# A small conditioning network with its activations as the stationary operand, and stencil coefficients made two iterations later

**Trace summary.** The page is one execution under the profiler, slowest core; times in us unless marked ns, Lnnn a source line. Parts: engine busy times, 40 slices in busy tenths (PEclk is TensorE's granted clock), DMA queues, the critical chain, the costliest instruction groups (busy, mean ns, idle before and its releaser), DMA issues.

```text
span 2050.3 us, 42793 instructions
## 1 busy us (share of the span) xinstructions
PE 1932.4 (94%) x13144; PEld 1590.1 (78%) x13144; DVE 1422.6 (69%) x4517; ACT 1416.1 (69%) x3717; POOL 1462.9 (71%) x1194
## 2 busy tenths in 40 slices
PE   4699999999999999999999999999999999999985
PEld 4478888878888888888887887888878788788764
DVE  3776777777677767777777766876777777676542
ACT  1477767776777777776777677677777677767761
POOL 0556777787777788777778777778877777887763
PEclk9799999999999999999999999999999999999998
DMA  6243333333233433334333323343332433333330
GB/s 202 94 144 110 115 127 139 127 123 134 88 145 119 147 122 121 123 104 138 128 127 132 125 99 134 119 147 127 120 124 98 142 124 128 136 120 103 120 116 11
DMA packets 113031, 251.28 MB, mean 123 GB/s; under 512 B 19426, under 2 KB 83170, under 8 KB 96610
## 3 DMA queue, kind: packets, MB, share of 16 engines
q1 hardware_dynamic: 109506, 246.64, 34.6%
q10 hardware_dynamic: 3488, 4.19, 0.6%
HBM read 242.42 MB, written 8.39 MB: 122 GB/s over the span
## 4 chain that ended last, share of the span: by engine, by line
POOL 40%; issue 29%; POOLq 26%; PE 2%; DVE 2%; DVEq 1%; DMA 0%; ACT 0%; SPq 0%
POOL bias L394 23%; POOL x_bias L400 4%; POOLq L1132 3%; POOL rstdB L389 3%; POOLq L1155 3%; POOL x L400 3%; POOL y L1104 3%; POOLq L1157 2%; POOLq L1159 2%; POOLq L1114 2%; POOLq L1116 2%; POOLq L1108 2%; POOL prod L397 2%; POOLq L1141 2%; POOLq L1112 2%
## 5 line engine op out<-in xcount | busy, mean ns | idle before, releaser
L394 POOL TENSOR_TENSOR bias<-mask_far,bias 128x512 f32<-128x512 f32 x512 | 694.3, 1376 | 28.6 <-POOLq L176 22.8
L289 ACT ACTIVATE probs<-probs,neg_max 128x256 f32<-128x256 f32 x1024 | 509.1, 498 | 229.1 <-DVE neg_max L352 226.9
L352 DVE CUSTOM_DVE_ANT_0 probs<-ST,bias 128x256 f32<-128x256 f32 x1024 | 382.5, 418 | 159.2 <-PE ST L236 152.9
L200 PE MATMUL ST<-ident,probs 128*128 128x128 f32 x2048 | 277.9, 274 | 2.9 <-ACT probs L289 2.9
L397 POOL TENSOR_TENSOR prod<-coef,y 128x512 f32<-128x512 f32 x192 | 252.9, 1317 | 28.6 <-issue 10.4
L200 PEld LDWEIGHTS ST<-ident,probs 128*128 128x128 f32 x2048 | 243.3, 142 | 33.8 <-ACT probs L289 5.2
L228 PE MATMUL G<-w_ff,hidden 128*128 128x256 f32 x1024 | 241.3, 385 | 0.0
L222 PE MATMUL G<-hT,w_ex 128*128 128x256 f32 x1024 | 236.7, 379 | 0.8 <-ACT hT L659 0.8
L222 PE MATMUL G<-hT,w_ff 128*128 128x256 f32 x1024 | 231.0, 384 | 5.6 <-ACT hT L282 1.1
L228 PE MATMUL G<-w_ex,hidden 128*128 128x256 f32 x1024 | 234.6, 382 | 0.0
L222 PEld LDWEIGHTS G<-hT,w_ff 128*128 128x128 f32 x1024 | 193.0, 191 | 38.4 <-ACT hT L282 13.2
(11 more groups left out here) (168 smaller groups left out, 3589.5 us busy)
## 6 DMA issues: line engine op xcount, KB each, us to landing
bias<-in_fside SPq DMA_DIRECT2D x128, 1024.0 KB, 4.9
w_ex<-in_L_cond_Wi SPq DMA_DIRECT2D x32, 1024.0 KB, 6.6
w_ex<-in_L_cond_Wo SPq DMA_DIRECT2D x32, 1024.0 KB, 8.5
ex_rows<-in_ex_rows SPq DMA_DIRECT2D x32, 384.0 KB, 4.5
xT<-in_xT SPq DMA_DIRECT2D x32, 256.0 KB, 2.7
x<-in_x SPq DMA_DIRECT2D x32, 256.0 KB, 2.7
out<-res SPq DMA_DIRECT2D x32, 256.0 KB, 2.2
w_ff<-in_L_cond_W ACTq DMA_DIRECT2D x2, 1024.0 KB, 11.4
```

The costliest lines, as they stand in the source:

```text
L200: last = pe.transpose(dst[:, c, r * P:(r + 1) * P], src[:, r, c * P:(c + 1) * P], ident[:, :])
L289: return act.activation(p, p, ACT.Exp, scale=-1.0, bias=neg_max[:, h % 2, r, h:h + 1], accum_out=denom[:, r, column(h):column(h) + 1])
L352: return dve.tensor_tensor_reduce(out=probs[:, h % RING, r, :], in0=ST[h % HEADS_PER_GROUP][:, r, :], in1=bias[:, h // HEADS_PER_GROUP % B ...
L394: return pool.tensor_tensor(out=t, in0=mask_far[:, :, :], in1=t, op=ALU.subtract)
```

**Old kernel.**

- time, median of 3: 2053.85 us (2053.46 to 2053.95)
- the profiled execution, its own time: 2052.13 us
- span of its profile: 2050.3 us
- TensorE (PE) busy: 1932.4 us, 94%
- VectorE (DVE) busy: 1422.6 us, 69%
- ScalarE (ACT) busy: 1416.1 us, 69%
- GpSimd (POOL) busy: 1462.9 us, 71%
- DMA, mean over the span: 123 GB/s
- TensorE granted clock, mean: 0.988

**Computes.**

```python
# block 0: for each batch b, x is 256 x 256
h = noise_encoding(t, 128)                    # 32 x 128
h = silu(h @ W1 + b1)                         # 32 x 512
h = h @ W2 + b2                               # 32 x 512
scale = (h @ Wsc + bsc)[:, None, :]           # 32 x 256
shift = (h @ Wsh + bsh)[:, None, :]
out = silu(scale * layer_norm(x, gamma, beta) + shift)   # moments over the whole 256 x 256
out = out @ W_in + b_in
out = silu(scale * layer_norm(out, gamma, beta) + shift)
x = out @ W_out + b_out + x
# block 1: attention with adaptive layer norm, 16 heads, then a feed-forward layer
emb = silu(sin_emb(timestep)) @ W_ada + b_ada            # 32 x 512: scale and shift of ln(x)
# ... scores + attention_bias, mask, softmax, values, W_o, feed-forward
# block 2: one of 8 experts for each batch, chosen by expert_idx
# block 3: gradients with coefficient grids A (2) and B (3), all 256 x 256
f_new = maximum(f + df(A_grid * f, B_grid * f) * dt, 0)
```

**Change tried.**

- The second layer and the two heads of the network take the activations (128 x 32) as the stationary operand and pass the weights' columns through. The four blocks of the contracted dimension go to four groups of 32 columns of the array, so four partial sums land on four groups of 32 partitions. They are copied to SBUF, and a product with `fold` (a matrix of 128 x 32 that has a one where the row's number modulo 32 is the column's) adds the four and turns the result back to features by batches.
- The first batch's transposed input is loaded in the prologue, and its moments, its variance, centring and scaling run between the layers of the network. The front of batch 0 leaves them out, by `again(front)` in place of `front is not None` at each of their steps (one of these places is shown in the diff).
- Of the conditioning, only the front's columns are made before the first modulation; the adaptive columns and the scaling of `w_q` come after the first `silu_product`, in `first_extras`.
- The stencil's coefficients are made after iteration 2 in place of after iteration 0. Their grids get a buffer of their own.
- GpSimd starts attention of batch 0 only when VectorE's part of the front of batch 0 is done.
- Loads: `W_in` has its own semaphore; gamma, beta and `xT` come ahead of the heads; `w_o`, `w_ff1`, `w_ff2`, the stencil matrices and the grids go from ScalarE's queue to SyncE's, behind the first batch's loads; TensorE waits for them after iteration 1.

```diff
@@ -127,8 +127,12 @@
         s_wsc, s_wsh = (w_ex2[:, i:i + 4, :] for i in (0, 4))
-        grids = [hidden[:, 4:6, :], hidden[:, 6:8, :], res[:, :, :], x2[:, :, :], xn2[:, :, :]]
+        s_grids = sb("s_grids", [5, CH, DIM])
+        grids = [s_grids[:, a, :, :] for a in range(5)]
         s_first, s_second = hidden[:, 0:2, :], hidden[:, 2:4, :]
+        fold = sb("fold", [BATCHES])
+        parts1 = gate[:, :, :].rearrange("p c n -> p (c n)")
+        parts2 = half_w[:, :, :].rearrange("p c n -> p (c n)")
...
@@ -179,6 +183,10 @@
+        def at(b, n):
+
+            return isinstance(b, int) and b == n
+
         def column(h):
@@ -400,11 +408,23 @@
+        def first_extras(dve):
+
+            dve.wait_ge(w_q_loaded, 16)
+            dve.tensor_scalar(w_q[:, :, :], w_q[:, :, :], -1.0 / math.sqrt(HD), None, ALU.mult)
+            dve.tensor_scalar(q_cols[:, :], cols[:, C_BQ:C_BQ + CH], -1.0 / math.sqrt(HD), None, ALU.mult).then_inc(w_q_scaled, 1)
+            for c in range(4):
+                dve.tensor_scalar(cond_all[:, :, 4 + c], ST[3][:, 0, c * BATCHES:(c + 1) * BATCHES], cols[:, C_ADA + c:C_ADA + c + 1],
+                                  1.0 if c < 2 else 0.0, ALU.add, ALU.add)
+            dve.drain()
+            dve.tensor_copy(cond[:, 4:8], cond_all[:, 0, 4:8])
+
+
         def sync_body(sp, front, attention, tail, last):
...
                 sp.wait_ge(xT_free, 1)
-            if front is not None:
+            if again(front):
                 sp.dma_start(xT[:, :, :], chunked("xT", front)).then_inc(xT_loaded, 16)
...
@@ -911,6 +931,9 @@
                 silu_product(dve).then_inc(act1_ready, 1)
+            if at(front, 0):
+                first_extras(dve)
+            if front is not None:
                 settle(dve, tanh1_ready, 1)
@@ -1011,6 +1034,9 @@
                 silu_product(dve).then_inc(act2_ready, 1)
+            if at(front, 0):
+                dve.drain().then_inc(first_front_done, 1)
+            if front is not None:
                 settle(dve, tanh2_ready, 1)
@@ -1057,6 +1083,8 @@
+            if at(attention, 0):
+                pool.wait_ge(first_front_done, 1)
             if attention is not None:
...
@@ -1176,7 +1204,7 @@
-        front_loads = [(w_in, "L0_cond_W_in"), (w_out, "L0_cond_W_out"), (w_k, "L1_cond_Wk"), (w_v, "L1_cond_Wv")]
+        front_loads = [(w_out, "L0_cond_W_out"), (w_k, "L1_cond_Wk"), (w_v, "L1_cond_Wv")]
         late_loads = [(w_o, "L1_cond_Wo"), (w_ff1, "L1_cond_W1"), (w_ff2, "L1_cond_W2")]
@@ -1185,27 +1213,36 @@
                 sp.dma_start(t_f[:, 0, :], d["condB_t"].rearrange("(a n) -> a n", a=1).to_broadcast([P, BATCHES])).then_inc(small_loaded, 16)
-                sp.dma_start(t_i[:, :], d["itok_B_34_63"].rearrange("(a n) -> a n", a=1).to_broadcast([P, BATCHES])).then_inc(small_loaded, 16)
                 sp.dma_start(s_w1, d["L0_cond_W1"]).then_inc(w1_loaded, 16)
                 sp.dma_start(s_ada, d["L1_cond_W_ada"].rearrange("(c p) n -> p c n", p=P)).then_inc(ada_loaded, 16)
+                sp.dma_start(xT[:, :, :], chunked("xT", 0)).then_inc(xT_loaded, 16)
                 sp.dma_start(s_w2, d["L0_cond_W2"].rearrange("(c p) n -> p c n", p=P)).then_inc(w2_loaded, 16)
+                for dst, name in ((gammaT, "gammaT"), (betaT, "betaT")):
+                    sp.dma_start(dst[:, :, :], d[name].rearrange("(c p) n -> p c n", p=P)).then_inc(norm_loaded, 16)
                 for dst, name in ((s_wsc, "L0_cond_Wsc"), (s_wsh, "L0_cond_Wsh")):
                     sp.dma_start(dst, d[name].rearrange("(c p) n -> p c n", p=P)).then_inc(heads_loaded, 16)
+                sp.dma_start(w_in[:, :, :], d["L0_cond_W_in"].rearrange("(c p) n -> p c n", p=P)).then_inc(w_in_loaded, 16)
                 sp.dma_start(w_q[:, :, :], d["L1_cond_Wq"].rearrange("(c p) n -> p c n", p=P)).then_inc(w_q_loaded, 16)
-                for dst, name in ((gammaT, "gammaT"), (betaT, "betaT")):
-                    sp.dma_start(dst[:, :, :], d[name].rearrange("(c p) n -> p c n", p=P)).then_inc(norm_loaded, 16)
-                sp.dma_start(dt_all[:, :], d["condB_dt"].rearrange("(a n) -> a n", a=1).to_broadcast([P, BATCHES])).then_inc(norm_loaded, 16)
-                sp.dma_start(expert[:, :], d["itok_B_0_7"].rearrange("(a n) -> a n", a=1)).then_inc(expert_loaded, 16)
                 for dst, name in front_loads:
...
                     sp.dma_start(rows[:, a, :], d[name].rearrange("(a n) -> a n", a=1).to_broadcast([P, DIM])).then_inc(front_loaded, 16)
-
-                def experts_may_load():
-                    sp.wait_ge(mlp_mm, 3)
+                sp.dma_start(dt_all[:, :], d["condB_dt"].rearrange("(a n) -> a n", a=1).to_broadcast([P, BATCHES])).then_inc(front_loaded, 16)
+                sp.dma_start(expert[:, :], d["itok_B_0_7"].rearrange("(a n) -> a n", a=1)).then_inc(expert_loaded, 16)
+
+                def late():
+                    for dst, name in late_loads:
+                        sp.dma_start(dst[:, :, :], d[name].rearrange("(c p) n -> p c n", p=P)).then_inc(late_loaded, 16)
+                    for dst, name in ((s_first, "firstT"), (s_second, "secondT")):
+                        sp.dma_start(dst, d[name].rearrange("(c p) n -> p c n", p=P)).then_inc(stencil_loaded, 16)
+                    for a in range(2):
+                        sp.dma_start(grids[a], d["L3_cond_A_grid"][a, :, :].rearrange("(c p) n -> p c n", p=P)).then_inc(grids_loaded, 16)
+                    for a in range(3):
+                        sp.dma_start(grids[2 + a], d["L3_cond_B_grid"][a, :, :].rearrange("(c p) n -> p c n", p=P)).then_inc(grids_loaded, 16)
+                    sp.wait_ge(mlp_mm, 4)
                     sp.wait_ge(expert_loaded, 16)
-                program(sp, sync_body, {0: experts_may_load})
+                program(sp, sync_body, {0: late})
                 sp.wait_ge(stored, 16)
@@ -1220,9 +1257,14 @@
                 pool.memset(v[:, :, :], 0.0).then_inc(v_end_cleared, 1)
-                pool.wait_ge(front_loaded, 16 * 8)
-
-                program(pool, pool_body, {})
+                pool.wait_ge(var1_ready, 1)
+                rsqrt(pool, varA[:, 0:1], rstdA[:, 0:1], 1).then_inc(rstd1_ready, 1)
+                settle(pool, var1_ready, 1)
+
+                def rows_here():
+                    pool.wait_ge(front_loaded, 16 * 8)
+
+                program(pool, pool_body, {0: rows_here})
@@ -1254,6 +1296,9 @@
+                dve.wait_ge(tables_made, 2)
+                dve.tensor_reduce(out=fold[:, :], in_=ident[:, :].rearrange("p (k b) -> p b k", b=BATCHES), axis=AX.X, op=ALU.add)
+                dve.drain().then_inc(fold_ready, 1)
                 dve.wait_ge(small_loaded, 16 * 3)
@@ -1284,35 +1329,48 @@
                 dve.tensor_scalar(emb[:, 3:5, :], emb[:, 1:3, :], 0.5, None, ALU.mult).then_inc(silu_half, 1)
+                dve.wait_ge(xT_loaded, 16)
+                partition_moments(dve, xT, 0).then_inc(moments1_ready, 1)
+                settle(dve, xT_loaded, 16)
                 dve.wait_ge(silu_tanh, 1)
...
                 for c in range(4):
-                    dve.tensor_scalar(hid[:, c, :], G[0][:, 0, c * BATCHES:(c + 1) * BATCHES], cols[:, C_B1 + c:C_B1 + c + 1], 0.5, ALU.add, ALU.mult)
+                    dve.tensor_scalar(hid[:, c, :], ST[0][:, 0, c * BATCHES:(c + 1) * BATCHES], cols[:, C_B1 + c:C_B1 + c + 1], 0.5, ALU.add, ALU.mult)
                 dve.drain().then_inc(silu_half, 1)
...
                 dve.scalar_tensor_tensor(out=hid[:, 8:12, :], in0=hid[:, 4:8, :], scalar=1.0, in1=hid[:, 0:4, :], op0=ALU.add, op1=ALU.mult).then_inc(mlp_act, 1)
+                dve.wait_ge(stats1_done, 1)
+                dve.tensor_copy(stat2[:, 1, :], C[:, 0, 0:2]).then_inc(stats1_read, 1)
+                global_variance(dve, 0).then_inc(var1_ready, 1)
+                settle(dve, stats1_done, 1)
                 dve.wait_ge(mlp_mm, 2)
-                for c in range(4):
-                    dve.tensor_scalar(hid[:, 12 + c, :], G[1][:, 0, c * BATCHES:(c + 1) * BATCHES], cols[:, C_B2 + c:C_B2 + c + 1], None, ALU.add)
-                dve.drain().then_inc(mlp_act, 1)
-
-                dve.wait_ge(w_q_loaded, 16)
-                dve.tensor_scalar(w_q[:, :, :], w_q[:, :, :], -1.0 / math.sqrt(HD), None, ALU.mult)
-                dve.tensor_scalar(q_cols[:, :], cols[:, C_BQ:C_BQ + CH], -1.0 / math.sqrt(HD), None, ALU.mult).then_inc(w_q_scaled, 1)
+                for a in range(2):
+                    dve.tensor_copy(parts1[:, a * DIM:(a + 1) * DIM], ST[1][:, a, :]).then_inc(mlp_act, 1)
+                dve.wait_ge(norm_loaded, 16 * 2)
+                dve.wait_ge(rstd1_ready, 1)
+                centre(dve, xT, 0).then_inc(xT_free, 1)
+                settle(dve, rstd1_ready, 1)
                 dve.wait_ge(mlp_mm, 3)
                 for c in range(4):
-                    dve.tensor_scalar(cond_all[:, :, c], F[:, 0, c * BATCHES:(c + 1) * BATCHES], cols[:, C_BSC + c:C_BSC + c + 1], 0.5, ALU.add, ALU.mult)
```

(86 more changed lines are left out.)

**Effect.** The kernel now needs 0.81% less time.

| | before | after |
|---|---|---|
| time, median | 2053.65 us (2052.26 to 2055.2, 6 runs) | 2036.83 us (2035.69 to 2038.15, 6 runs) |
| ratio, 95% interval | | 0.9919 [0.9907, 0.9932] |
| span of the profile | 2050.3 us | 2034.9 us |
| first product of the front starts | 39.37 us | 28.39 us |
| first scores of iteration 1 start | 74.75 us | 57.35 us |

What follows compares the result with a forecast made beforehand. The prediction took the kernel's start as one serial chain on which TensorE and VectorE take turns; -12.3 (network) - 5.6 (coefficients) + 1.3 (given back) = -16.6 us, so 2037.3 us, range 2033.0 to 2042.0.

Steps and rivals of the forecast that it cites:

- That what leaves the chain at the start comes off the end: Kernel start, one serial chain: every microsecond removed there should come off the whole time, as later iterations follow one another.
- The network's section: From 14.6 us through layers, heads and coefficients: first matmul at 27.1 us instead of 39.37, 12.3 us gained.
- the lower level as a risk: TensorE, mostly waiting in the network, may get the lower clock there, doubling the short stages and costing 3 to 4 us.
- The other risk: In the prologue, the earlier start may wait for weights; no separate size given.
- The coefficients: Stencil coefficients hold VectorE from 57.57 to 63.16 us before the next moments; moving them takes 5.6 us off the path.
- The give-back: Behind the third iteration VectorE waits 4.27 us for the scores, so about 1.3 of the 5.6 us come back.
- The small gain from GpSimd's row addition: A possible small further gain, unsized, where the row addition no longer runs beside the second centring.
- The strongest way to the other side: Late coefficients beside GpSimd take twice as long, stalling the pipeline; low clock and late loads leave about 2055 us; given little.

**Why the prediction was right, and which terms were mis-sized.**

The kernel went from 2053.65 to 2036.83 us. The main cause is that about 15 us of work left the serial chain of the first 75 us, in three parts of nearly the same size: the network's products in column groups (with them alone undone the first product of the front, the one with `w_in`, started 5.1 us later and the kernel took 2041.5 us), the first batch's moments beside the network (with them back behind it 4.8 us later, 2042.76 us) and the stencil's coefficients no longer ahead of the second batch (with them back there the next product with a weight matrix, `w_k`, started 5.4 us later, 2042.68 us). With all three undone together `w_k` started 15.0 us later and the kernel took 2051.22 us, so by the medians they make 14.3 of the 16.8 us, each time set beside the kernel before on its own chip. The 2.5 us that are left (0.8 to 4.7 by the interval) belong to what stays of the change, such as the adaptive columns, which no longer stand ahead of the first modulation.

**That what leaves the chain at the start comes off the end.** Right. TensorE is 17.4 us ahead at the first scores (57.35 against 74.75 us), and 16.8 us ahead 1,900 us later. The steady iterations run at the same pace.

**The network's section, forecast 12.3 us, measured 11.0.** The first product of the front starts at 28.39 us, not at 27.1. The forecast took each product in column groups as 1.1 us, then a copy and a turning (the product with `fold`) of 2.4 us behind it. The term that was mis-sized is the two products themselves: they were taken as 1.07 us each, from the same amount of columns in iteration 1 of the trace before, and took 1.94 us each, 1.7 us together. They run at TensorE's lower level, 1.2 GHz. A pass of 512 columns took 1062 ns there; with the layer repeated eight times in a row the passes fell to 592 ns, and the products of the heads behind them took 1.07 us. The eight passes of each turning and of the modulation were forecast at 0.22 us each, from the 7.01 us of the old layers. They took that, since those old layers ran at the lower level too, 32 passes of 0.22 us; after the repeated layer eight such passes took 1.08 instead of 1.91 us. So a duration from the neighbourhood carried its level with it, and one from elsewhere did not. The prediction named the lower level as a risk, at 3 to 4 us; it was worth 1.7 us, as only the two products had been priced at the upper one. The start was 14.66 us, as assumed, and the copies, biases and waits took 0.4 us less than their round figures, which leaves 1.3 us. The other risk that it named, that the earlier start waits for weights, did not come: in the first 80 us of the changed kernel the one wait that ended with a load is VectorE's for the network's input, up to 6.09 us.

The page of the Trainium skill "TensorE: Matmul & The Clock Gate", part 1, "What's actually happening", has TensorE throttled by default and released by activity. By that rule the trace agrees: the same passes took 1062 ns at first and 592 ns once the layer had been repeated.

**The coefficients, forecast 5.6 us of gain less 1.3 us given back.** The 5.6 us is about right: with them back behind iteration 0 the next weight product starts 5.4 us later, and between the traces of before and after the gain there is 5.3 us. They took 5.6 us, but without them a small step of the second batch's moments runs beside GpSimd and takes 0.54 instead of 0.21 us. The give-back was over-sized. Behind the third iteration VectorE is busy with them until 142.2 us and reaches its logits 1.7 us later than its lead of 16.6 us would have it, but TensorE had other products to run: its next transposes keep the lead of 16.6 us (144.64 against 161.21), and the scores after them start 16.3 us ahead. So 0.3 us came back, and the kernel in which the coefficients alone were moved gives the same 0.3 us. They go in one wait: TensorE waited 0.72 to 0.74 us for VectorE's `inv_wide` in the five kernels with late coefficients and 0.46 to 0.48 us in the three with early ones. The forecast treated VectorE's delay as the kernel's delay; what counts is when TensorE next waits for it. The coefficients did slow down beside GpSimd, from 5.6 to 6.7 us; of that too no more than the 0.3 us reached TensorE. With the coefficients gone from the old place, the second batch's centring is over before GpSimd starts masking and takes 0.74 instead of 1.76 us, but nothing waits for it: the scores wait for the product with `w_q`.

**The small gain from GpSimd's row addition.** It was named without a size: the addition was to run no longer beside the second centring. The second centring of batch 0 took 0.75 instead of 1.74 us, 1.0 us on the chain; two products of the same front at TensorE's lower level gave 0.6 of it back (3.78 instead of 3.40 us, and 0.58 instead of 0.38). The Trainium skill's "GPSIMD Engine Reference", section 1 "Specifications", has GpSimd's SBUF interfaces shared with VectorE, in contention with instructions of two SBUF inputs; the centring has two, and the traces agree, 0.75 us alone and 1.74 to 1.77 us beside GpSimd.

**The sum.** Forecast 12.3 + 5.6 - 1.3 = 16.6 us, measured 16.8. By the starts in the two traces, 10.98 us are gained up to the first product of the front, 0.36 in the front of batch 0 and 5.26 by the absent coefficients, which is 16.6 us where the second batch's `w_k` starts (51.27 against 67.87). The product with `w_q`, 1.89 instead of 2.65 us at another level, makes it 17.4 at the first scores. Then 0.8 us go in iterations 1 and 2, 0.3 behind the late coefficients, and 0.5 come back in the loop: 16.8. That the forecast is so close is partly luck, as errors cancel: the network's section was 1.3 us too large and the coefficients 0.3 too large, the give-back 1.0 too large the other way, and 0.4 of the front and about half a microsecond of levels were not in the sum at all.

**The strongest way to the other side**, late coefficients that take twice as long beside GpSimd and stall the pipeline, did not happen. The 5.6 us did stretch to 6.7, but the pipeline hid all but 0.3 us.

**What stays open.** Undone one by one, the three parts cost 4.4 us (the column groups), 5.7 (the moments) and 5.6 (the coefficients) by the medians, 15.7 in all, but 14.3 together. In the traces they put TensorE 5.5, 6.9 and 6.9 us behind at the scores of batch 2 (19.3 in all), and 14.3 together; there the three profiled executions were 1.1 to 1.4 us longer than their kernels' medians, and the one of all three together was 0.8 us shorter. In those traces products of iterations 0 to 2 run at a different level in each kernel: `w_q`'s eight passes took 1.89 us in the changed kernel and 2.65 us in the one before, and with the coefficients early one `w_out` product took 3.41 instead of 1.97 us. A microsecond or two between these kernels goes with that and not with the part that was moved; which part belongs to which was not separated. In the same way the changed kernel's lead falls from 16.8 to 15.6 us in the draining iterations of the two profiled executions, where transposes that took 0.66 us before took 1.12 us. The profiled execution of the kernel before, 2052.13 us, was 1.5 us under its median and that of the changed kernel at its own, so the medians do not show this loss.

**What to carry to other kernels.**

In a prologue that is one serial chain, look at what stands on it without need (moments that need only a load, coefficients that are used three iterations later) before the products themselves: here, by the starts on the chain, the two moves were worth 10.2 us and the new form of the products 5.1. A layer with 32 columns of activations, 32 weight loads long, was shorter here with the activations as the stationary operand in four column groups, even though a copy and a turning are added: 4.4 instead of 7.0 us, both at TensorE's lower level. And take a duration for a sum from the same stretch of the trace: products of the same number of columns in column groups took 1.07 us in iteration 1 and 1.94 us in the prologue. A delay of one engine is priced by when the busiest engine next waits for it: 1.7 us of VectorE's delay cost 0.3 us here.

**What the runs showed of the hardware.**

The granted clock in the records does not tell TensorE's level in this prologue. These are the stretches from 10 to 26 us of the changed kernel and of the one with six products of 512 columns added ahead of the network, in that order (columns: stretch, its length, busy time and instructions of PE, PEld, DVE, ACT, POOL, granted clock, DMA share, GB/s):

```profile
10.00:26.00 16.00, 13.29 (x66) 9.98 (x66) 7.59 (x30) 2.13 (x4) 0.57 (x1) 1.00 0.97 318
```

```profile
10.00:26.00 16.00, 12.71 (x66) 9.29 (x66) 7.64 (x32) 2.13 (x4) 0.58 (x1) 0.56 0.97 318
```

The network's second layer took 1.94 us in both, in passes of 1062 ns, where the same passes took 592 ns at the upper level; yet one record says 1.00 and the other 0.56. The durations are what to go by: in the changed kernel `w_in`'s eight passes took 3.78 us at 28.39 us and 1.89 us at 60.80 us.

The page of the Trainium skill "TensorE: Matmul & The Clock Gate", part 1, "Seeing it yourself", warns that the clock's trace events on this chip have been observed to be unreliable. The two rows agree.

The upper level did not last. With products added from 2.01 to 8.89 us, eight passes at 10.75 us took 1.05 us, and eight of the same shape at 12.63 us took 1.89 us. With the second layer run eight times in a row (14.66 to 23.00 us) the upper level was still there for the next four stages, up to 28.3 us; then TensorE waited 3.29 us for VectorE, and `w_in` at 31.56 us ran at the lower one again, 3.78 us for its eight passes.
